# Where the one-hot build of the sum passes reads its row of column numbers: SBUF or PSUM

**Profile.** The page is one execution under the profiler, slowest core; times in us unless marked ns, Lnnn a source line. Parts: engine busy times, 40 slices in busy tenths (PEclk is TensorE's granted clock), DMA queues, the critical chain, the costliest instruction groups (busy, mean ns, idle before and its releaser), DMA issues. The chain is left out here.

```text
span 6125.8 us, 75709 instructions
## 1 busy us (share of the span) xinstructions
PE 2884.1 (47%) x15390; PEld 2348.7 (38%) x15391; DVE 2884.3 (47%) x9271; ACT 806.2 (13%) x1888; POOL 4153.3 (68%) x4170
## 2 busy tenths in 40 slices
PE   4566666674333333733333335333333545545456
PEld 2444444443333333433333334333333434444445
DVE  4676767763333333333333334333333445656556
ACT  3222222131000000300000002000000222222220
POOL 3777777605777777177777772777777477777772
PEclk7787777786565666855566557655566656665665
DMA  3222222222222222422222222222222111111111
GB/s 90 54 52 54 53 53 53 46 116 95 52 51 52 52 51 52 180 53 51 52 52 51 52 51 61 52 54 52 52 52 52 41 29 29 29 29 28 29 28 32
DMA packets 267823, 331.85 MB, mean 54 GB/s; under 512 B 156267, under 2 KB 186091, under 8 KB 267563
## 3 DMA queue, kind: packets, MB, share of 16 engines
q0 software_dynamic: 133120, 249.04, 17.9%
q1 hardware_dynamic: 134458, 80.64, 4.3%
HBM read 259.44 MB, written 67.79 MB: 53 GB/s over the span
## 5 line engine op out<-in xcount | busy, mean ns | idle before, releaser
L617 POOL DMA_INDIRECT rows<-tab_rel,idx_slot x1664 | 1620.7, 974 | 845.7 <-issue 839.0
L617 POOL DMA_INDIRECT rows<-tab_gat,idx_slot x1664 | 1717.0, 1032 | 663.5 <-issue 640.3
L680 PE MATMUL ps<-s_mat,rows 128*128 128x128 f32 x4992 | 1149.0, 423 | 2084.8 <-DMA rows<-tab_rel,idx_slot 1391.1
L680 PEld LDWEIGHTS ps<-s_mat,rows 128*128 128x128 f32 x4992 | 1070.7, 326 | 2162.8 <-issue 2162.8
L693 DVE TENSOR_TENSOR acc<-acc,ps 128x128 f32 x2496 | 721.1, 289 | 2069.9 <-PE ps L680 1790.6
L617 POOL DMA_INDIRECT rows<-tab_typ,idx_slot x832 | 807.5, 971 | 355.5 <-issue 351.8
L1035 PE MATMUL ps<-s_mat,g_weighted 128*128 128x128 f32 x3328 | 684.2, 369 | 171.8 <-DVE s_mat L636 171.2
L636 DVE TENSOR_TENSOR s_mat<-iota,dst_rel 128x512 f32<-128x512 f32 x1040 | 710.1, 686 | 64.3 <-issue 43.1
L1035 PEld LDWEIGHTS ps<-s_mat,g_weighted 128*128 128x128 f32 x3328 | 589.5, 266 | 244.0 <-issue 208.0
L1008 DVE TENSOR_TENSOR acc<-acc,ps 128x128 f32 x1664 | 476.8, 287 | 123.2 <-PE ps L1039 22.5
L953 ACT ACTIVATE g_dist<-ps,neg_p 128x512 f32<-128x512 f32 x416 | 285.9, 687 | 1526.0 <-PE ps L898 1502.0
(11 more groups left out here) (154 smaller groups left out, 2370.9 us busy)
## 6 DMA issues: line engine op xcount, KB each, us to landing
tab_rel<-p_stage SPq DMA_DIRECT2D x100, 512.0 KB
rows<-tab_gat,idx_slot POOLq DMA_INDIRECT x1664
rows<-tab_rel,idx_slot POOLq DMA_INDIRECT x1664
rows<-tab_typ,idx_slot POOLq DMA_INDIRECT x832
tab_typ<-p_stage SPq DMA_DIRECT2D x50, 128.0 KB
g_dtm_i<-in_dst_row SPq DMA_DIRECT2D x52, 65.0 KB, 2.3
idx_slot<-idx_src SPq DMA_DIRECT2D x208, 4.0 KB, 1.7
idx_slot<-idx_rel SPq DMA_DIRECT2D x208, 4.0 KB, 1.7
```

Of the source, the lines that this page charges most:

```text
L617: nc.gpsimd.indirect_dma_start(out=rows[:, j, 0:width], out_offset=None, in_=table[:, :], in_offset=bass.IndirectOffsetOnAxis(ap=idx_slot[ ...
L680: last = nc.tensor.matmul(ps[:, j % 2, k * P:(k + 1) * P], rows[:, j * QT + k, 0:D], s_mat[:, j % 2, k, :], start=True, stop=True)
```

**Timings so far.**

| What | Value |
|---|---|
| time, median of 3 runs | 6137.14 us (6132.98 to 6137.98) |
| span of the profiled execution | 6125.8 us (no other time of it is listed) |
| busy: GpSimd (POOL) / VectorE (DVE) / TensorE (PE) | 4153.3 / 2884.3 / 2884.1 us |
| sum-pass matmuls (L680): idle before them | 2084.8 us, of it 1391.1 until rows of the relational tables land, 636.5 until rows of the type table do |
| sum-pass additions (L693): 2496 of 128x128, mean | 289 ns, idle before them 2069.9 us, of it 1790.6 until L680's matmuls |
| one-hot build (L636): 1040 in all passes, min/median/max | 665/684/759 ns |
| gathers (L617) of the relational tables: min/median/max | 940/944/1465 ns |
| gathers (L617) of the type table: min/median/max | 940/944/1465 ns |
| chain that ended last | its 1% on TensorE is the final stage |

**Task.**

```python
h = jnp.maximum(_layernorm(x, axis=-1), 0.0)
x = x + L0(h)   # attention: softmax over each node's edges, then segment_sum
x = x + L1(h)   # two relational layers, each:
                #   xt = einsum('nd,rde->rne', x, W); msg = xt[rel, src]
                #   relu(segment_sum(msg, dst) + x @ SW + b)
x = x + L2(h)   # msg = one of two linear maps of h[src], by the edge's type
                #   relu(segment_sum(msg, dst) + h @ W_self.T + b_self)
x = x + L3(h)   # attention again, with a projection
```

**Patch.** At the start of each sum pass VectorE copies `iota` (128x128) into PSUM bank 7, which those passes do not use otherwise, and waits for that copy. The builds of the sum passes take their numbers from the copy. Those of the attention passes still read `iota` in SBUF. The other input (`dst_rel`) and the output (`s_mat`) stay in SBUF everywhere.

```diff
+        counted = sem("counted")
...
-        def build_s(dve, n, g, slot):
+        iota_ps = ps[:, 7, 0:P]
+
+        def build_s(dve, n, g, slot, columns):
 
             dve.wait_ge(multiplied, n * NQ + SLOT_QUADS - 1 + g)
-            return nc.vector.tensor_tensor(s_mat[:, slot, :, :], iota[:, :].unsqueeze(1).to_broadcast([P, QT, P]),
+            return nc.vector.tensor_tensor(s_mat[:, slot, :, :], columns.unsqueeze(1).to_broadcast([P, QT, P]),
                                            dst_rel[:, bass.ds(g * QT, QT)].unsqueeze(2).to_broadcast([P, QT, P]),
                                            ALU.is_equal)
...
                 def _(dve):
+                    nc.vector.tensor_copy(iota_ps, iota[:, :]).then_inc(counted, 1)
+                    dve.wait_ge(counted, n)
                     with dve.Fori(0, ROUNDS) as q:
                         for j in range(-1, SLOT_QUADS):
                             if j + 1 < SLOT_QUADS:
-                                build_s(dve, n, q * SLOT_QUADS + j + 1, (j + 1) % 2).then_inc(s_ready, 1)
+                                build_s(dve, n, q * SLOT_QUADS + j + 1, (j + 1) % 2,
+                                        iota_ps).then_inc(s_ready, 1)
...
-                    build_s(dve, n, G * NC + j, j % 2).then_inc(s_ready, 1)
+                    build_s(dve, n, G * NC + j, j % 2, iota[:, :]).then_inc(s_ready, 1)
```

**Effect.** New time over old: 0.9879, so faster.

| | before | after |
|---|---|---|
| time, median of 4 runs | 6135.06 us (6129.49 to 6137.98) | 6057.41 us (6054.83 to 6062.76) |
| ratio of after to before, 95% interval | | 0.9879 [0.9865, 0.9893] |
| span of the profiled execution | 6125.8 us | 6061.0 us |
| busy: GpSimd / VectorE | 4153.3 / 2884.3 us | 4088.8 / 2880.3 us |

The kernel is 1.2% faster. First the groups of the page after that answer to the earlier trace rows, with the two forms of the build (columns as there).

What follows compares the result with a forecast made beforehand. GpSimd's back-to-back gathers were taken to bound the sum passes. From an unchanged 6137 us, 49.9 and 22.1 us go, 72 us in all, with three added copies under 0.5 us each: 6066 us, range 6052 to 6090 us.

Steps and rivals of the forecast that it cites:

- GpSimd sets the pace of the sum passes, and what VectorE does there is off the path: Sum passes: GpSimd issues gathers 1.25 us apart; VectorE's work matters only where it holds GpSimd up.
- A gather that starts inside a build is held, and the two SBUF inputs are the reason: Sum passes: a gather starting 0.05 us after a build takes 1.45 us, not 0.94; one PSUM input ends this.
- which input, the writing or the length: Rival, sum passes: the build's long writing or dst_rel in SBUF collides; time stays 6137 or 6140 us; within 0.2%: 0.09.
- The sum of 72 us: Sum passes: at 0.944 us per gather, wide tables' gathers lose 49.9 us and the type table's 22.1 us.
- A longer build would be absorbed: Sum passes: if the build takes somewhat longer from PSUM, VectorE's over 5 us idle in every 10 us absorbs it.

**Why the prediction was right, and what it did not see.**

The prediction forecast 6066 us (6052 to 6090); measured were 6057.41 us, and a drop of 77.65 us of the medians where 72 us were summed.

**GpSimd sets the pace of the sum passes, and what VectorE does there is off the path.** Held. With an unused comparison ahead of each build that reads one input from PSUM, VectorE worked 431 us more and the kernel took 6049.48 us, no more than the changed kernel. The passes became shorter by 46.7 and 20.6 us while the gathers became shorter by 47.0 and 20.7 us.

**A gather that starts inside a build is held, and the two SBUF inputs are the reason.** This was right of the build, and it is the main cause of the outcome: before, all 132 gathers counted at 0.05 to 0.45 us into a build took over 1.0 us, up to 1.465 us; after, none of 187. It is that both inputs lie in SBUF, and not which input, the writing or the length: with the destinations in PSUM and the numbers in SBUF the kernel took 6053.61 us and no gather stretched; with an unused comparison of two SBUF inputs ahead of every second build it took 6109.26 us and gathers of up to 1.467 us were back; an unused reduction as long as a build, with one SBUF input and nothing in PSUM, held none of the 24 gathers that started 0.12 to 0.5 us inside it. The attention passes, whose builds still read both inputs from SBUF, kept their 1.72 ms of gather time. The Trainium skill (SBUF — State Buffer, Who interferes with whom) says that a VectorE instruction with two SBUF inputs contends with a GpSimd instruction that reads SBUF, its second input coming through an interface that the two share. The traces agree that the two contend, with the 0 of 187 against 132 of 132. That the gather's read of its index list is what waits fits this, but no run here moved the index list, so it stays open.

**The sum of 72 us.** It took the undisturbed gather as 0.944 us. After the change the mean is 0.946 us, so the traces show 67.7 us of gather time gone. The ratio's interval, 0.9865 to 0.9893, is a drop of 66 to 83 us; 67.7 us lies in it. The timed medians differ by 10 us more than the traces account for. The spans of the two profiled executions differ by 64.8 us: the one before, of 6125.8 us, was quicker than the executions timed before (6129.49 to 6137.98 us), and the one after was the slowest of its four (a time is 1.8 us longer than its execution's span). So the 10 us lie within the scatter of executions of one kernel; what makes them scatter was not found.

**A longer build would be absorbed.** It did not come to that: 683 ns from PSUM, 680 ns from SBUF in the same execution. The Trainium skill (VectorE: DVE Perf Modes, The TRN2 errata, the table of cycles) puts the fixed part of a VectorE instruction at 58 cycles from SBUF to SBUF and 120 from PSUM to SBUF; by that the build would be an estimated 65 ns longer at the 0.96 GHz given there. The trace does not agree for this instruction, whose other input is in SBUF: the difference is 3 ns.

**What the prediction did not see.** It spoke of builds and gathers meeting, as if any build could. In fact nearly only the second build of each batch of two quads meets one. Of the builds before that have a row of their own in the timeline, 142 second builds held a gather to over 1.0 us, and 1 first build. With only the second builds' numbers back in SBUF the ratio to before was 1.0002. An expectation of the study failed on this too: an unused comparison of two SBUF inputs ahead of every build was to cost 40 to 110 us, and the kernel took 6057.01 us, with 28 gathers over 1.0 us: the comparison ahead of the first build pushes the one ahead of the second 0.6 us later, away from the gathers' starts. The prediction also named only the build as harmful, which holds in the sum passes; in the attention passes copies with a single SBUF input hold gathers as well (last section).

**What to carry to other kernels.**

Where GpSimd issues gathers back to back and sets the pace, look at the longest of them beside the median: a tail (1465 ns against 944 ns here) that begins inside VectorE instructions with two SBUF inputs is time to be had by moving one input of those to a free PSUM bank, whichever is the smaller. Instructions with two SBUF inputs are not the only ones to look for: copies held gathers in the attention passes here. What such an instruction costs hangs on when it starts relative to the gathers: the same comparison cost nothing in one place and 41 us in another. So test it where the program really puts it, and expect that other changes to VectorE's order can bring it back or take it away.

**What the hardware showed that was not expected.**

- The hold ends before the build does. A gather that started 0.05 us inside was 0.51 us longer, one that started 0.29 us inside 0.28 us longer: both waits end 0.56 to 0.57 us after the VectorE instruction started, which is recorded as 0.68 or 0.69 us long. A gather that starts 0.01 us before a build is not touched, so only its beginning waits, not its 0.94 us. Even the first moment inside a build does no harm: in the kernel before, none of the 30 gathers that started 0.00 to 0.02 us after a build's start was held, and all 21 at 0.05 us were.
- Two SBUF inputs are not the only thing that holds a gather. In the attention passes of the changed kernel some gathers take up to 2.39 us, and the longest of them begin inside a copy with a single SBUF input. One place, VectorE and GpSimd:

```profile
226.28 0.26 DVE L875 COPY g_run_row<-g_runs 1x128 f32<-1x128 f32 x1
226.48 0.25 DVE L876 COPY g_come_row<-g_coming 1x128 f32<-1x128 f32 x1
226.65 0.67 DVE L991 TENSOR_TENSOR g_weighted<-rows,g_e_e 128x512 f32<-128x512 f32 x1
227.26 0.67 DVE L639 TENSOR_TENSOR s_mat<-iota,dst_rel 128x512 f32<-128x512 f32 x1
```

```profile
226.37 2.39 POOL L618 DMA_INDIRECT rows<-tab_gat,idx_slot  x1 [0.30 <-issue]
```

  The first instruction with two SBUF inputs starts 0.28 us after the gather. In the sum passes a build that starts after a gather never stretched it, so here the copies must have held it first, and the two instructions behind them, which follow without a pause, went on holding it: its last 0.94 us begin 0.56 us after the start of the build. All 20 gathers that began inside this copy took 2.30 to 2.39 us, and all 24 inside another copy with one SBUF input (`g_back_reset<-same_row`) 2.24 to 2.26 us. No run took these copies out, so what in a copy holds a gather, and the reduction does not, stays open.
- The batch's own rhythm sets the loss. Matmuls start when the rows land, so the builds keep much the same distance to the gathers over the pass: in the kernel before, 184 of the 312 second builds of a batch start within 0.2 us ahead of a gather, and none of the first builds does. Half of the builds cause the whole loss.
- The undisturbed gather differs between profiled executions, with a median of 0.944 us in some and 0.947 us in others, which over 2496 gathers is 7 us. The reason was not found; it is a tenth of the effect.
